# Cross-attention, two layers: x and weights also stored transposed, float32 projection of x, weight totals by transposes, new instruction orders

**Profile.** How to read it: one execution, slowest core, us unless ns; L and a number is a source line. 1 busy time by engine, 2 the same in 40 slices (tenths; PEclk the granted TensorE clock), 3 DMA queues, 4 the chain that set the end, 5 groups by cost and what they waited for, 6 DMA issues and landing times.

```text
span 464.6 us, 7967 instructions
## 1 busy us (share of the span) xinstructions
PE 443.7 (96%) x2433; PEld 371.6 (80%) x2433; DVE 366.8 (79%) x898; ACT 383.7 (83%) x819; POOL 365.0 (79%) x321
## 2 busy tenths in 40 slices
PE   8798899999999999999999999999999999799796
PEld 8686667887888888888888878888888878687596
DVE  3798978788886988778787888779877887578774
ACT  4899889987999789987899879987899879872473
POOL 0567699979999799887999789987999699963400
PEclk9999999999999999999999999999999999999999
DMA  9400200021100210020200210001100010000001
GB/s 262 130 24 24 71 24 2 23 72 34 36 23 1 72 47 23 24 55 18 70 23 1 71 49 23 24 18 55 46 1 0 3 46 1 0 0 25 23 1 45
DMA packets 23896, 17.29 MB, mean 37 GB/s; under 512 B 1055, under 2 KB 23854, under 8 KB 23854
## 3 DMA queue, kind: packets, MB, share of 16 engines
q1 hardware_dynamic: 23706, 16.66, 11.8%
...
## 4 chain that ended last, share of the span: by engine, by line
PE 79%; ACT 8%; DVE 5%; POOL 4%; issue 4%; DVEq 0%; POOLq 0%; ACTq 0%
PE ps_l L654 11%; PE ps_l L655 10%; PE ps_l L656 9%; PE ps_s L800 9%; PE ps_s L654 8%; PE ps_s L656 8%; PE ps_s L655 8%; ACT p L1048 3%; PE ps_s L774 3%; PE ps_s L841 3%; DVE max L1257 2%; POOL wsum L1376 2%; PE ps_l L687 2%; ACT p L1001 2%; PE ps_s L768 2%
## 5 line engine op out<-in xcount | busy, mean ns | idle before, releaser
L1376 POOL TENSOR_TENSOR wsum<-wsum,p 128x512 f32<-128x512 f32 (+1 forms) x88 | 116.3, 1322 | 13.4 <-ACT p L1007 11.8
L1383 POOL TENSOR_TENSOR p_lo<-p,p_hi 128x512 fp32r<-128x512 f32 (+1 forms) x91 | 117.2, 1295 | 2.6 <-ACT p_hi L1015 2.4
L1001 ACT ACTIVATE p<-s_sb,min 128x512 f32<-128x512 f32 (+1 forms) x104 | 75.4, 726 | 7.5 <-DVE min L1171 5.3
L1171 DVE CUSTOM_DVE_ANT_0 s_sb<-ps_l,cb 128x512 f32<-128x512 f32 (+1 forms) x104 | 70.4, 685 | 13.3 <-ACT p L1001 5.5
L1007 ACT ACTIVATE p<-p,r 128x512 f32<-128x512 f32 (+1 forms) x104 | 74.9, 728 | 1.4 <-DVE r L1178 1.3
L1192 DVE TENSOR_TENSOR p1T_lo<-ps_s,p1T_hi 128x512 fp32r<-128x512 f32 (+1 forms) x91 | 60.6, 683 | 14.4 <-ACT p1T_hi L1056 13.9
L1257 DVE TENSOR_REDUCE max<-ps_s 128x1 f32<-128x804 f32 x58 | 57.1, 992 | 10.0 <-PE ps_s L656 8.6
L1056 ACT CAST p1T_hi<-ps_s 128x512 fp32r<-128x512 f32 (+1 forms) x91 | 52.0, 586 | 14.9 <-PE ps_s L800 12.1
L1015 ACT CAST p_hi<-p 128x512 fp32r<-128x512 f32 (+1 forms) x104 | 63.5, 624 | 0.5 <-PE ps_l L656 0.4
L1048 ACT ACTIVATE p<-ps_s,bias 128x1206 f32<-128x1206 f32 (+1 forms) x58 | 53.6, 927 | 3.6 <-DVE bias L1268 3.1
L800 PE MATMUL ps_s<-ident,p 128*128 128x128 f32 (+1 forms) x364 | 49.6, 273 | 1.5 <-ACT p L1048 1.5
...
## 6 DMA issues: line engine op xcount, KB each, us to landing
...
```

The source lines that it names most:

```text
L1001: nc.scalar.activation(p0[0:m, ring0(i), :], s0_sb[0:m, (a + i) % 2, :], ACT.Exp, bias=min0[0:m, i:i + 1], scale=-1.0, accum_out=sum0[0:m, ...
L1171: nc.vector.tensor_tensor_reduce(out=s0_sb[0:m, (a + i) % 2, :], in0=ps_s0[0:m, (a + i) % 2, :], in1=cb[a % 2][0:m, :], scale=-SCALE, scal ...
L1376: nc.gpsimd.tensor_tensor(total, total, p0[0:m, ring0(i), :], ALU.add).then_inc(wsum_done, 1)
L1383: nc.gpsimd.tensor_tensor(p0_lo[0:m, h, :], p0[0:m, ring0(i), :], p0_hi[0:m, h, :].bitcast(F32), ALU.subtract).then_inc(p0_lo_done, 1)
```

**Starting point.**

| | before |
|---|---|
| time, median of 3 runs | 467.99 us (467.49 to 468.92) |
| profiled execution: span, first to last instruction | 464.6 us |
| granted TensorE clock, mean | 1.000 |
| TensorE in the chain of work that ended last | 79% |
| TensorE matmul busy | 443.7 us, 96% |
| VectorE busy | 366.8 us, 79% |
| ScalarE busy | 383.7 us, 83% |
| GpSimd busy | 365.0 us, 79% |
| moved by DMA | 17.29 MB |

**Reference program.**

```python
def layer0(emb, latent, Wq, bq, Wk, bk, Wv, bv, gamma, beta):
    q = emb @ Wq + bq
    k = latent @ Wk + bk
    v = latent @ Wv + bv
    w = softmax(einsum('bte,bme->btm', q, k) / sqrt(E), axis=1)
    x = einsum('btm,bme->bte', w, v) + emb
    mu, var = mean(x, -1), var(x, -1)
    return (x - mu) * rsqrt(var + EPS) * gamma + beta

def layer1(query, key, Wq, bq, Wk, bk, Wv, bv, Wo, bo):
    Q, K, V = query @ Wq + bq, key @ Wk + bk, key @ Wv + bv
    weights = softmax(einsum('bqh,bkh->bqk', Q, K) * HIDDEN_DIM ** -0.5, axis=-1)
    return query + einsum('bqk,bkh->bqh', weights, V) @ Wo + bo
```

**Modification.** The host passes x in its transposed form as well, the weights that were transposed on the chip only in transposed form, and seven vectors as the columns of one array. On the chip `turn_x`, `turn_wq`, `turn_wk`, `turn_vectors`, the splitting of x and the repeated bias columns are gone. xT is loaded into two buffers, and `project_q0` is one float32 product in place of the split one. The folded matrix of layer 0 stays float32. `sum_rows0` transposes the weight totals, and VectorE sums the rows out of PSUM. The row-bias products `weigh_u0` and `weigh_u1` stay on GpSimd. `ctx_high` has one more wait. All four written orders are new; that of TensorE's steady part is shown, the rest of the lists is left out. `make_w1` is shortened in the same way as `make_w0`, which replaces the lines of `pre0`.

```diff
 TENSOR_STEADY = (
-    ("scores0", "a", 7), ("weigh0", "a", 2), ("scores1", "b", 0), ("scores1", "b", 1), ("scores1", "b", 2),
-    ("scores1", "b", 3), ("turn_x", "c", 0), ("weigh0", "a", 3), ("scores0", "a", 8), ("weigh0", "a", 4),
-    ("scores0", "a", 9), ("turn_x", "c", 1), ("scores1", "b", 4), ("scores1", "b", 5), ("scores1", "b", 6),
-    ("scores1", "b", 7), ("weigh0", "a", 5), ("scores0", "a", 10), ("project_q0", "c", 0), ("scores1", "b", 8),
...
+    ("project_q0", "c", 0), ("weigh0", "a", 4), ("scores1", "b", 4), ("scores1", "b", 5), ("scores1", "b", 6),
+    ("scores1", "b", 7), ("turn_ctx", "a", 3), ("scores0", "a", 9), ("weigh0", "a", 5), ("weigh0", "a", 6),
+    ("scores0", "a", 10), ("scores1", "b", 8), ("scores1", "b", 9), ("scores1", "b", 10), ("scores1", "b", 11),
+    ("project_bias0", "c", 0), ("scores0", "a", 11), ("weigh0", "a", 7), ("scores0", "a", 12), ("turn_ctx", "c", 0),
...
 )
...
+            def load_xT(c):
+
+                if c >= 2:
+                    sp.wait_ge(qw0_ps, c - 1)
+                sp.dma_start(xT_sb[c % 2][:], xT[bass.ds(c, 1)].rearrange("o (c p) t -> p (o c) t", p=P)
+                             ).then_inc(xT_loaded[c % 2], 16)
...
-                sp.dma_start(wq_sb[0], wq0.rearrange("(c p) h -> p c h", p=P)).then_inc(w_loaded[0], 16)
+                sp.dma_start(wqT[0], wqT0.rearrange("(h p) e -> p h e", p=P)).then_inc(w_loaded[0], 16)
+                load_xT(0)
                 load_x(0)
                 for g in range(GROUPS):
                     load_ctx(0, g)
-                sp.dma_start(wq_sb[1], wq1.rearrange("(c p) h -> p c h", p=P)).then_inc(w_loaded[1], 16)
-                sp.dma_start(wk_sb[1], wk1).then_inc(w_loaded[1], 16)
-                for k, v in enumerate((bq1, bk1, bv1, gamma, beta)):
-                    sp.dma_start(vec_rows[1][k:k + 1, :], v.rearrange("(o e) -> o e", o=1)).then_inc(cols_loaded[1], 16)
+                sp.dma_start(wqT[1], wqT1.rearrange("(h p) e -> p h e", p=P)).then_inc(w_loaded[1], 16)
+                sp.dma_start(wkT[1], wkT1.rearrange("(h p) l -> p h l", p=P)).then_inc(w_loaded[1], 16)
                 load_x(1)
+                load_xT(1)
                 for g in range(GROUPS):
                     load_ctx(1, g)
...
                 if c < B:
+                    load_xT(c)
                     for g in range(GROUPS):
                         load_ctx(c, g)
                     load_x(c)
...
-            def turn_x(a, c):
-                ps = x_bank(a, c)
-                if ps is ps_misc:
-                    misc_free("turn_x", a, c)
-                if c == 0:
-                    pe.wait_ge(x_loaded[a % 2], 16 * (a // 2 + 1))
-                for t in range(TB):
-                    mm = nc.tensor.transpose(ps[:, t * P:(t + 1) * P], x_sb[a % 2][:, t, c * P:(c + 1) * P],
-                                             ident[:])
-                mm.then_inc(xT_ps, 1)
-
             def project_q0(a, _):
-                pe.wait_ge(xT_lo_done, EC * (a + 1))
+                pe.wait_ge(xT_loaded[a % 2], 16 * (a // 2 + 1))
                 misc_free("project_q0", a)
                 if a == 0:
-                    pe.wait_ge(weights_lo_done, 1)
+                    pe.wait_ge(a0_done, 1)
                 for c in range(EC):
-                    mm = split3(ps_misc[:], a0_hi[:, c, :], a0_lo[:, c, :], xT_hi[:, c, :], xT_lo[:, c, :],
-                                start=(c == 0), stop=(c == EC - 1))
+                    mm = nc.tensor.matmul(ps_misc[:], a0_sb[:, c, :], xT_sb[a % 2][:, c, :], start=(c == 0), stop=(c == EC - 1))
                 mm.then_inc(qw0_ps, 1)
...
                 pe.wait_ge(wsum_done, summed(a, MT - 1))
                 misc_free("sum_rows0", a)
                 for t in range(TB):
-                    mm = nc.tensor.matmul(ps_misc[:, t:t + 1], wsum[a % 2][:, t * P:(t + 1) * P], ones[:, 0:1],
-                                          start=True, stop=True)
+                    mm = nc.tensor.transpose(ps_misc[:, t * P:(t + 1) * P], wsum[a % 2][:, t * P:(t + 1) * P], ident[:])
                 mm.then_inc(rowsum_ps, 1)
...
-            def turn_wq(n, ps):
-
-                for h in range(EC):
-                    for c in range(EC):
-                        mm = nc.tensor.transpose(ps[:, h * E + c * P:h * E + (c + 1) * P],
-                                                 wq_sb[n][:, c, h * P:(h + 1) * P], ident[:])
-                mm.then_inc(wT_turned, 1)
...
+            def row_of(ps, col, rows_in):
+
+                for h in range(EC):
+                    mm = nc.tensor.matmul(ps, col[:, h:h + 1].broadcast_to([P, P]), rows_in[:, h, :],
+                                          start=(h == 0), stop=(h == EC - 1))
+                return mm
...
+            def make_w0(_, i):
 
                 if i == 0:
+                    pe.wait_ge(w_loaded[0], 16 * 2)
+                    make_a(0, s1_bank(2)).then_inc(a0_ps, 1)
                 elif i == 1:
+                    pe.wait_ge(cols_loaded, 16)
+                    row_of(s1_bank(0)[:, 0:E], bk_col[0], wqT[0]).then_inc(u0_ps, 1)
                 else:
                     for h in range(EC):
...
-                turn_wq(0, s1_bank(0))
-                pe.wait_ge(wk0_loaded, 16)
-                turn_wk(0, s1_bank(1)).then_inc(wT_turned, 1)
-                turn_vectors(0, ps_acc0)
-                turn_x(0, 0)
-                turn_x(0, 1)
-                pe.wait_ge(wT_copied, 2)
-                make_a(0, s1_bank(2)).then_inc(made_ps, 1)
...
             def ctx_high(a, g):
                 act.wait_ge(ctxT_ps, GROUPS * a + g + 1)
                 lo, hi = group_cols(g)
+                if a >= 2:
+                    act.wait_ge(s1_ps, KC * TB * (a - 1) - KC + min((hi - 1) // CHUNK, KC - 1) + 1)
                 nc.scalar.copy(ctxT_hi[a % 2][:, lo:hi], ctx_bank(a, g)[:, 0:hi - lo]).then_inc(ctxT_hi_done, 1)
...
-            def x_turned(a, c):
-                act.wait_ge(xT_ps, EC * a + c + 1)
-                if c == 0 and a > 0:
-                    act.wait_ge(qw0_ps, a)
-                nc.scalar.copy(xT_hi[:, c, :], x_bank(a, c)[:]).then_inc(xT_done, 1)
...
-            def xT_low(a, c):
-                dve.wait_ge(xT_done, EC * a + c + 1)
-                nc.vector.tensor_tensor(xT_lo[:, c, :], x_bank(a, c)[:], xT_hi[:, c, :].bitcast(F32), ALU.subtract
-                                        ).then_inc(xT_lo_done, 1)
...
                 dve.wait_ge(rowsum_ps, a + 1)
-                nc.vector.tensor_copy(rowsum0[:], ps_misc[:, 0:TB]).then_inc(rowsum_done, 1)
+                nc.vector.tensor_reduce(rowsum0[:], ps_misc[:].rearrange("p (t m) -> p t m", m=P), AX_X, ALU.add
+                                        ).then_inc(rowsum_done, 1)
...
+TURNED = {"xT": "x", "wqT0": "L0_xattn_Wq", "wkT0": "L0_xattn_Wk", "wqT1": "L1_xattn_Wq", "wkT1": "L1_xattn_Wk",
+          "wvT1": "L1_xattn_Wv"}
+COLUMNS = ("L0_xattn_bq", "L0_xattn_bk", "L1_xattn_bq", "L1_xattn_bk", "L1_xattn_bv", "L0_xattn_gamma", "L0_xattn_beta")
```

More of the change, by code:

```diff
@@ L201 @@
 VECTOR_HEAD = (
[27 rows of a table removed]
-    ("ctxT_low", 2, 2),
[13 rows of a table added]
+    ("moments0", 0, 1), ("ctxT_low", 1, 2), ("normalised", 0, 0), ("normalised", 0, 1), ("max0", 1, 4),
[11 rows of a table added]
+    ("moments0", 1, 1), ("normalised", 1, 0), ("normalised", 1, 1), ("finish", 0, 0), ("recip0", 2, 4),
+    ("max0", 2, 5), ("max0", 2, 6), ("finish", 0, 1), ("bias_row1", 1, 0), ("q1_low", 1, 0), ("recip0", 2, 5),
 )
 VECTOR_STEADY = (
[15 rows of a table removed]
[14 rows of a table added]
 )
 VECTOR_TAIL = (
[30 rows of a table removed]
-    ("finish", 7, 0), ("finish", 7, 1),
[10 rows of a table added]
+    ("normalised", 6, 0), ("normalised", 6, 1), ("finish", 5, 0), ("max0", 7, 4), ("bias_row1", 6, 0),
[9 rows of a table added]
+    ("normalised", 7, 0), ("normalised", 7, 1), ("finish", 6, 0), ("finish", 6, 1), ("q1_low", 7, 0),
[9 rows of a table added]
+    ("finish", 7, 1),
 )
@@ new lines @@
+    ("sum_weights", 0, 6), ("ctx_low", 1, 0), ("sum_weights", 0, 7), ("sum_weights", 0, 8), ("sum_weights", 0, 9),
+    ("sum_weights", 0, 10), ("sum_weights", 0, 11), ("sum_weights", 0, 12), ("p0_low", 1, 0), ("sum_weights", 1, 1),
+    ("p0_low", 1, 1), ("rsqrt_var", 0, 0), ("sum_weights", 1, 2), ("rsqrt_var", 0, 1), ("weigh_u1", 0, 0),
+    ("p0_low", 1, 2), ("sum_weights", 1, 3), ("weigh_u0", 2, 0), ("p0_low", 1, 3), ("ctx_low", 1, 1),
+    ("sum_weights", 1, 4), ("p0_low", 1, 4), ("sum_weights", 1, 5), ("p0_low", 1, 5), ("p0_low", 1, 6),
@@ new lines @@
+    ("sum_weights", 1, 6), ("ctx_low", 1, 2), ("sum_weights", 1, 7), ("sum_weights", 1, 8), ("p0_low", 1, 7),
+    ("p0_low", 1, 8), ("p0_low", 1, 9), ("sum_weights", 1, 9), ("residual1", 0, 0), ("sum_weights", 1, 10),
+    ("p0_low", 1, 10), ("sum_weights", 1, 11), ("ctx_low", 1, 3), ("sum_weights", 1, 12), ("p0_low", 1, 11),
```

(225 more changed lines are left out.)

99 lines of the change are left out of this document (28 added, 71 removed), and 450 rows, old and new, of tables (GPSIMD_HEAD, GPSIMD_STEADY, SCALAR_HEAD, SCALAR_STEADY).

**After the run.** The edit hardly moved the run time (-0.45%).

| | before | changed |
|---|---|---|
| time, median of 20 runs each | 467.19 us (466.11 to 468.92) | 464.79 us (463.55 to 467.06) |
| ratio to before | 1 | 0.9955 (95% interval 0.9942 to 0.9968) |
| span of the profiled execution | 464.6 us | 464.9 us |

The change makes the kernel 0.45% faster, 2.4 us. The forecast was 10.5 us. The profiled execution of the changed kernel took 466.8 us, so it is one of its slower ones: the two profiles show the same span although the medians differ by 2.4 us. They serve to find places, and the medians to size them.

What follows compares the result with a forecast made beforehand. The prediction took TensorE to bound the kernel where the change acts. 7.3 us over eight sequences, 3 at the start and 1.3 for weights' turns sum to 11.6; less 1.1 for waits, it gave 457.5 us, range 451 to 463.

Steps and rivals of the forecast that it cites:

- the price of TensorE's work in the middle: TensorE, each sequence: x's transposes 0.88 us less, float32 projection 0.32 more, row sums 0.35 less; net 0.91 us less.
- that in the middle other engines don't matter: From 110 to 360 us TensorE is busy 248.8 of 250 us; ScalarE and VectorE are not the limit.
- 3 at the start: Before the first scores: without turning Wq, Wk and x, their inputs are ready near 12.2 instead of 15.2 us.
- 1.3 for the weights' turns: On TensorE, the later turns of layer two's weights go as well, about 1.3 us.
- 0.9 for x and the row sums: First sequence's share of TensorE's net saving per sequence, 0.91 us, with the float32 projection's extra 0.32 us counted.
- times 8: The net 0.91 us saved on TensorE per sequence, taken for all eight sequences: 7.3 us.
- The rival that was named: New orders, interlocking through one PSUM bank and small rings: TensorE waits 1.5 us more per sequence, 470 us; slower had 0.04.
- 1.1 us off for waits: First two sequences and the last: other engines end many waits there, so 1.1 us is taken off the gain.

**Why the prediction was right on TensorE's work and wrong on the time.**

The kernel took 464.79 us, against 467.19 before. The prediction said 457.5 us, range 451 to 463. The direction was right; the size was four times too large, and the time lies above the range.

**The main cause.** The change does remove TensorE's work as counted, but in the changed kernel TensorE's clock falls once and VectorE and GpSimd hold each other up in the middle and in sequence 1. Mending these three gives back 4 to 5 of the missing 7.3 us. With unread products put into TensorE's idle stretches in sequence 0, which kept the clock up, the kernel took 463.6 us. With, as well, a wait that keeps one GpSimd instruction off VectorE's bias rows (the four instructions that add bias rows to x) it took 462.3 us. With GpSimd's order around the normalisation of sequence 1 changed as well it took 460.4 us, ratio to the kernel before 0.9853 (0.9832 to 0.9875) against 0.9955 (0.9942 to 0.9968) for the change as it stands.

**Right: the price of TensorE's work in the middle.** The prediction took 0.91 us off each sequence: eight transposes of x less, a float32 projection 0.32 us longer than the split one, row sums 0.35 us shorter. The float32 projection measured 1.71 us, the forecast 1.72, and the row sums 0.44 as forecast. With VectorE and GpSimd kept apart, the period in the middle is 52.36 us against 53.33 before, 0.97 less.

**Wrong: that in the middle other engines don't matter.** TensorE was busy 248.8 of 250 us before, and the prediction concluded that what it issues less is gained. In the changed kernel every other period is 53.3 us, as before. VectorE's fourth bias instruction and GpSimd's context subtraction start within 0.01 us of each other; in the slow periods VectorE's takes 1.57 instead of 0.48 us, and TensorE starts what comes behind it 0.9 us later. With only a wait added that keeps the two apart, the alternation was gone and the kernel took 463.7 us, some 0.9 us less by the ratios, though the intervals overlap. The kernel before had such a meeting too, one bias instruction of 0.88 us in sequence 1 and none in the middle; the changed kernel has them in two of the four middle sequences.

**Wrong: the first sequence, taken as 5.2 us gained by its end (3 at the start, 1.3 for the weights' turns, 0.9 for x and the row sums).** In the median nothing was gained there, by the estimate from the traces: behind layer 1's first product the changed kernel takes 401.9 us against 404.2, which is all of the 2.4 us. In the profiled pair 2.7 us were lost, in an execution 2.0 us above the median. Three parts of it are seen:

- The start gained 0.9 to 2.2 us, not 3. The first scores begin at 14.21 us before the change and at 13.31 in the profile of the changed kernel (one trace each). Six later traces, whose programs are the same in this part, have them between 11.98 and 13.20 us. What differs is when TensorE's clock record at full speed begins, 7.3 us in the changed kernel's profile and 4.5 in the earliest. Until then the products for the folded matrix start 0.21 us apart, and 0.11 after, so they took 1.68 us in one and 1.06 in the other. At 5.6 us, closest to the 5.3 us of the profile before, the scores begin at 12.50, 1.7 us earlier. The prediction had the projection of x run from 7.1 us; it ran from 9.18 in the changed kernel's profile and from 7.86 at the earliest, since the bias row and the small products, 1.7 us, were put ahead of it. First the changed kernel's profile, then the earliest trace, that of the kernel with only the wait added:

```profile
5.99 1.68 PE L814 MATMUL ps_s<-p 128*128 128x128 f32 x8
7.51 1.03 PE L821 MATMUL ps_s<-p,cols 128*128 128x256 f32 x4
9.18 1.96 PE L676 MATMUL ps_l<-xT_sb,a_sb 128*128 128x512 f32 x4
13.31 0.50 PE L637 MATMUL ps_l<-qw_hi,ctxT_lo 128*128 128x512 f32 x1
...
5.29 1.06 PE L814 MATMUL ps_s<-p 128*128 128x128 f32 x8
7.86 1.96 PE L676 MATMUL ps_l<-xT_sb,a_sb 128*128 128x512 f32 x4
11.98 0.50 PE L637 MATMUL ps_l<-qw_hi,ctxT_lo 128*128 128x512 f32 x1
```

- TensorE then stands idle for 1.58 and 1.06 us behind VectorE, and its granted clock falls from 2.4 to 1.2 GHz, in the profile from 41.4 to 48.2 us. In two pairs of traces that are level before the fall (ninth weighing product at 38.9 us, and at 37.6 us) the one with the fall reaches layer 1's first product 2.5 and 1.7 us later. The median over the runs gained 1.4 us from the filled idle time. The Trainium skill, page "TensorE: Matmul & The Clock Gate", section "What's actually happening", gives 1.2 GHz as the rate after an idle time; the trace agrees, with the fall behind these two idle stretches. The kernel before, busy 2.72 of 4 us in the same place against 2.30, kept its clock.
- Even with the clock at 1.00 layer 1's first product comes 47.3 us behind the first scores in each of the three kernels with filled idle time, against 46.2 us before the change; the forecast had it 2.2 us shorter than before. Four preparing steps moved out of the way on VectorE gave no time by themselves (465.0 us, with one more collision), and 463.2 us together with the wait against 463.7 for the wait alone. Two steps of VectorE in sequence 0 are stretched in these three, 1.8 and 1.2 us instead of 0.68, against 1.00, 1.13 and 0.93 before; what that costs was not measured. What holds sequence 0, with the orders new on all engines, was not isolated.

**Wrong: sequence 1 and the last ones as part of "times 8".** Sequence 0 to 1 grew by 1.1 us instead of shrinking: a variance step of two numbers per partition took 1.09 us and a normalising step 1.45 instead of 0.41 us, both beside GpSimd's subtraction for the low part of the weights (1.29 us). With GpSimd's order changed the distance fell from 54.47 to 53.01 us and the time by 1.9 us (462.32 to 460.44), of which about 0.5 us is an earlier start of that execution. At the end, sequence 5 to 6 took 1.7 us less than before, and from 6 on 0.2 us more (49.82 + 35.6 against 48.84 + 36.4): 1.5 us less together where 2.7 was expected. The cause was not sought.

**The rival that was named.** The prediction's strongest other side was that the new orders, through the shared PSUM bank and small rings, would make TensorE wait 1.5 us more per sequence. TensorE did wait more, but where the cause was found it was another: VectorE and GpSimd stretching each other's instructions. The size was 0.9 us in two of four middle sequences, 1.5 us in sequence 1 and the fall of the clock in sequence 0; not enough to make the kernel slower. The prediction's sum had 1.1 us off for waits in the first two sequences and the last, and nothing for the middle.

**Open.** Some 3 us between the mended kernel (460.4 us) and the forecast (457.5), in sequence 0 and at the end.
